# More idle products ahead of the main phase, and another order of its first full slot

**Profile.** The page is one execution under the profiler, slowest core; times in us unless marked ns, Lnnn a source line. Parts: engine busy times, 40 slices in busy tenths (PEclk is TensorE's granted clock), DMA queues, the critical chain, the costliest instruction groups (busy, mean ns, idle before and its releaser), DMA issues. The chain is left out here.

```text
span 828.9 us, 15400 instructions; the slowest of 8 cores (822.6 to 828.9 us)
## 1 busy us (share of the span) xinstructions
PE 735.5 (89%) x3902; PEld 521.1 (63%) x3902; DVE 650.6 (78%) x4405; ACT 335.7 (41%) x1065; POOL 202.0 (24%) x709
## 2 busy tenths in 40 slices
PE   8999999999999999768587558799999999999897
PEld 5666666666777777455544435467766766776485
DVE  7899999999999999997999866653675477546514
ACT  2445444444444444481825003443343334433321
POOL 3455555554444444230300000000000000000000
PEclk9999999999999999886868679999999999999999
DMA  9500000000000000010200021000003000200101
GB/s 169 125 2 2 2 2 2 2 2 2 2 2 2 2 2 2 1 51 1 102 1 0 1 66 30 0 1 1 0 1 96 1 2 30 66 1 1 47 1 49
DMA packets 11218, 18.05 MB, mean 22 GB/s; under 512 B 2441, under 2 KB 3075, under 8 KB 11131
## 3 DMA queue, kind: packets, MB, share of 16 engines
q1 hardware_dynamic: 11131, 17.07, 7.9%
HBM read 13.14 MB, written 3.93 MB: 21 GB/s over the span
## 5 line engine op out<-in xcount | busy, mean ns | idle before, releaser
L62 PE MATMUL hh_warm<-idle 128*128 128x256 bf16 x646 | 118.2, 288 | 0.0
L62 PEld LDWEIGHTS hh_warm<-idle 128*128 128x128 bf16 x646 | 57.0, 103 | 18.6 <-issue 0.8
L367 ACT ACTIVATE y_scaled<-hh_y,off_and_ab_inv 120x119 f32<-120x119 f32 (+58 forms) x118 | 36.8, 311 | 74.4 <-DVE junk_y L502 74.4
L652 DVE SCALAR_TENSOR_TENSOR pivot_table<-q_inv,fold_noff,pivot_table 120x12 f32<-120x12 f32 (+1 forms) x354 | 64.5, 224 | 0.0
L273 PE MATMUL hh_matrix<-u_row,vn_row 1*120 1x120 f32 x236 | 55.9, 317 | 8.3 <-DVE u_row L522 5.5
L1427 POOL TENSOR_TENSOR rs<-ve,half_power 120x1 f32<-120x1 f32 x16 | 8.8, 550 | 223.3 <-DVE ve L1767 223.3
L359 ACT ACTIVATE hh_c_norm<-hh_c_s,half_power 120x1 f32<-120x1 f32 x118 | 34.8, 295 | 63.7 <-DVE junk L468 63.7
L649 DVE RECIPROCAL q_inv<-pivot_table 120x12 f32<-120x12 f32 (+1 forms) x354 | 59.6, 209 | 0.1
L273 PEld LDWEIGHTS hh_matrix<-u_row,vn_row 1*120 1x120 f32 x236 | 33.9, 181 | 39.1 <-DVE u_row L522 39.1
L193 POOL TENSOR_TENSOR qt<-qt,q_add 120x120 f32<-120x120 f32 x118 | 53.2, 451 | 14.0 <-ACT q_add L377 7.8
L257 PE MATMUL hh_y<-mat_a,hh_c_xcol 120*120 120x120 f32 x236 | 55.9, 320 | 0.4 <-POOL hh_c_xcol L201 0.4
(11 more groups left out here) (486 smaller groups left out, 2078.2 us busy)
## 6 DMA issues: line engine op xcount, KB each, us to landing
front_x<-in_x SPq DMA_DIRECT2D x1, 3840.0 KB, 23.9
x<-in_x SPq DMA_DIRECT2D x16, 240.0 KB, 4.5
out<-x SPq DMA_DIRECT2D x16, 240.0 KB, 2.6
raw<-in_L_gnn_W_lang SPq DMA_DIRECT2D x1, 1024.0 KB, 6.9
raw<-in_L_gnn_W_grav SPq DMA_DIRECT2D x1, 1024.0 KB, 5.4
raw<-in_L_gnn_W_O SPq DMA_DIRECT2D x1, 1024.0 KB, 5.6
raw<-in_L_gnn_W_V SPq DMA_DIRECT2D x1, 1024.0 KB, 8.2
w<-in_L_gnn_W SPq DMA_DIRECT2D x2, 256.0 KB, 24.1
```

What stands on the lines that cost most here:

```text
L62: nc.tensor.matmul(bank[:, 0:WARM_COLUMNS], idle[:, 0:P], idle[:, 0:WARM_COLUMNS], start=True, stop=True)
L367: A(ys[:, rest], ps_y[0:N, rest], ACT.Copy, scale=pair_inv[:, 0:1]).then_inc(hh["ys"], 1)
L652: V.scalar_tensor_tensor(table[:, i, part[g]], qinv[g][:, 0:per], fold_e2[:, i - 1:i], table[:, i, part[g]], ALU.mult, ALU.add).then_inc(s ...
```

**Old kernel.**

| what | before |
|---|---|
| median of two timed runs | 846.56 us (839.66 and 853.47) |
| profiled execution, its time | 831.0 us |
| its span on the slowest core | 828.9 us |
| busy: PE, DVE, ACT, POOL | 735.5, 650.6, 335.7, 202.0 us |
| mean granted TensorE clock, this core | 0.949 |
| granted clock, 480 to 484, 484 to 488 us | 0.72, 0.50 |
| granted clock, 500 to 532 us | 1.00 |
| stats, mv, ve, rs, sh of graph 2 ahead of the maxima of graph 3 | 530.95 to 532.87 us |
| maxima of graph 3 (DVE L1739 x2) | from 532.79 us, 1.28 us |
| exponentials (ACT L1631), then hid (ACT L1621) | from 533.51, at 535.32 us |
| first graph, PE L1470 and L1473 | 2.07 and 1.78 us |
| second graph, PE L1470, L1473 on the chain | 1.13, 0.86 us |
| sign product, PE L349 | 0.76 us, from 487.50 |

**Computes.**

```python
# x [128, 120, 512], adj [120, 120]
h = relu(layernorm(x))
# layer 0: eigenvectors of the normalized Laplacian, then a non-local block per graph
_, U = eigh(Ln(adj))
agg = einsum('vn,bvd->bnd', U, h)
out = relu(agg @ W1 + b1) @ W2 + b2
g, phi = maxpool2(conv(out, g_w)), maxpool2(conv(out, ph_w));  theta = conv(out, th_w)
y = softmax(theta @ phi) @ g
z = batchnorm(conv(y, wo_w)) + out
x = x + einsum('nv,bvd->bnd', U, z) + z
# layer 1: cosine and distance kernels between the nodes of a graph
h = relu(layernorm(x))
K = w * K_cosine(h @ W_lang.T, adj) + (1 - w) * K_gauss(h @ W_grav.T, adj)
x = x + (K @ (h @ W_V.T)) @ W_O.T
```

**Change tried.**

`WARM_SOLVES` goes from 40 to 76, `WARM_TAIL` from 12 to 18, `WARM_END` from 4 to 6; 12 idle products are new behind the product with `zl` (`WARM_SIGNS`) and 14 ahead of the transposes of `prob` in slot 1 of the first body (`WARM_ENTRY`). In slot 0 of that body stage 0 of the new quad now stands ahead of stage 4 of the old one on every engine, so that ScalarE makes `hid` ahead of the exponentials. The statistics of graph 2 move on VectorE from the end of the opening to behind the maxima of graph 3, still ahead of the scaling.

```diff
--- before.py
+++ after.py
@@ -48,7 +48,8 @@
 
 
 WARM_COLUMNS = 256
-WARM_SOLVES, WARM_TAIL, WARM_END, WARM_LAST = 40, 12, 4, 12
+WARM_ENTRY = 14
+WARM_SOLVES, WARM_SIGNS, WARM_TAIL, WARM_END, WARM_LAST = 76, 12, 18, 6, 12
 
 
 def count_rows(wide):
@@ -342,6 +343,7 @@
             pe.wait_ge(hh["qt"], STEPS)
             nc.tensor.matmul(ps_a[0:N, 0:N], zl[:, :], qt[:, :], start=True, stop=True).then_inc(s_tp, 1)
 
+            warm_products(nc, keep.idle, ps_c, WARM_SIGNS)
             pe.wait_ge(s_hot_end, 1)
             warm_products(nc, keep.idle, ps_c, WARM_TAIL)
             pe.wait_ge(s_tail, 3)
@@ -1386,11 +1388,11 @@
                     body(QUADS + 1, 1, False, False, True)
                 return run
 
-            def stages(slot, first, second):
+            def stages(slot, first, second, third=True):
 
                 i, c = slot // HALF, slot % HALF
                 behind, ahead = [(i - 1, HALF + c)] * (first if i else second), [(i, c)] * first
-                return ahead + behind if c in AHEAD_FIRST else behind + ahead
+                return ahead + behind if c in AHEAD_FIRST or (slot == 0 and not third) else behind + ahead
 
             @block.sync
             def _(sp):
@@ -1433,7 +1435,7 @@
 
                 def body(t, par, first, second, third):
                     for slot in range(SLOTS):
-                        for i, s in stages(slot, first, second):
+                        for i, s in stages(slot, first, second, third):
                             if s == 7:
                                 scale(t, par, i)
                         if second and "diag_l" in vector_steps(slot):
@@ -1602,7 +1604,9 @@
 
                 def body(t, par, first, second, third):
                     for slot in range(SLOTS):
-                        for i, s in stages(slot, first, second):
+                        for i, s in stages(slot, first, second, third):
+                            if slot == 1 and s == 5 and not third:
+                                warm_products(nc, keep.idle, rot[2], WARM_ENTRY)
                             layer1(t, par, i, s, first)
                         for p, part in parts_in(slot, second, third):
                             layer2(p, part, t)
@@ -1884,14 +1888,15 @@
                         if i:
                             layer1(0, 0, i - 1, 6)
                     layer1(0, 0, QUAD - 2, 7)
-                    layer1(0, 0, QUAD - 2, "stats")
 
                 def body(t, par, first, second, third):
                     for slot in range(SLOTS):
-                        for i, s in stages(slot, first, second):
+                        for i, s in stages(slot, first, second, third):
                             layer1(t, par, i, s)
                             if s == 4 and first and second and VECTOR_SLOT["both"] == slot:
                                 layer2("both", t)
+                            if s == 4 and slot == 0 and not third:
+                                layer1(0, 0, QUAD - 2, "stats")
                             if s in LATER_STEP:
                                 layer1(t, par, i, LATER_STEP[s])
                         for p in complete_in(slot, second, third):
```

**After the run.** The edit hardly moved the run time (-0.48%).

The changed kernel takes 829.73 us (median of 43 executions), the one before 834.03 us (median of 42, the first two among them); the ratio is 0.9952, with a 95% interval of 0.9936 to 0.9969. By the ratio that is 4.0 us less. In 12 of the 43 (835.38 us or more) the granted clock of two or four cores was held down, and in nine of the 42 by their times (839.3 us or more); the medians of the others are 827.87 and 833.70 us, 5.8 us apart. 842 us was forecast, in 833 to 850: the difference came nearly as forecast, the level did not.

The account below looks back on a forecast made before the run. The bound was taken as a chain hopping between TensorE, VectorE and ScalarE, with TensorE's clock often at 1.2 GHz; 2.35 + 2.0, about 4.4 us off 846.56, gave 842 us, range 833 to 850.

Parts of the forecast that it names:

- The level: Whole kernel: 846.56 us taken as the time before the change, from which 4.4 us came off to give 842.
- the scaled prob comes earlier: First full slot: with the maxima ahead of the statistics, the scaling starts only 0.85 us earlier.
- The forecast for this stretch: First full slot: the end of the eight transposes goes from 538.95 to about 536.9, a gain of 2.0 us.
- The 14 idle products ahead of the transposes of prob: First full slot: they bridge TensorE's wait, so the products behind run at 0.9 us instead of 1.71.
- The output product leaves the path: First full slot: with hid ahead of the exponentials, the output product is off the path; no size of its own.
- The idle products through solves and signs: Start of the main phase: a held clock gains 2.0 us on the first graph's products, 0.35 on the sign product.
- The way to the other side: Start of the main phase: clock falls anyway, 36 products end at 484.5, sign product 5.3 us late, about 850 us.

**Why the difference was forecast well and the time was not.**

**The level.** The forecast took 846.56 us, the median of two executions, as what the kernel before takes, and subtracted 4.4. That step failed: the base of the sum was mis-sized. The profiled execution beside it had taken 831.0 us, and the two lay 13.8 us apart; 42 executions have a median of 834.03 us, 12.5 us lower. 834.03 less 4.4 is 829.6, and 829.73 was measured. Of the disagreement the forecast made a wide range, 833 to 850 us, around the wrong number, and did not ask which of the numbers was undisturbed. The profiled execution, which lay among the lowest of what followed, was left out of the level. That the difference came near 4.4 is luck in part, as its two terms erred in opposite ways (below); and in the executions without held cores it was 5.8 us, more than the sum of the stretches, for which no run gives the reason.

**The main cause of the gain** of 4.0 us is the place of the statistics of graph 2 on VectorE. They had stood ahead of the maxima that all of the first slot waits for. With their move alone, the stretch from the phi product of the last graph of quad 0 to that of the first of quad 1 fell from 20.04 us (median of the cores) to 17.34; with the whole change it is 17.55. On one chip and in executions without held cores, that move alone took 4.2 us off the kernel and the whole change 4.5 (medians of six and of three). The stretch gains in two ways: the scaled prob comes earlier, and the products behind it are no longer run at half clock, as TensorE's clock no longer falls ahead of them. On core 4, from the last graph's phi product to the reciprocal of the row sums, it was 13.50 us (522.04 to 535.54) and is 12.58 (520.32 to 532.90): 0.92 us, where 0.85 was forecast. The rest, 1.6 us of the median 2.5, is the clock. Two comparisons bear this out: on core 2 of the kernel before, whose clock did not fall, the stretch was 18.49 us, 0.93 more than with the change; and with the new order but no idle products there, it was 17.56 us where the clock held and 19.1 where it fell.

**The forecast for this stretch** was 2.0 us and it measured 2.5. The size was read on one core, 4, where it came as 2.2; the eight cores of the kernel before spread from 18.49 to 21.08 us, and their median was there to be read.

**The 14 idle products ahead of the transposes of prob** were credited with the clock. That is half true. With them and the new order the full clock held on all 20 cores that were not at 0.81 (whole change twice, and once without the products added to solves and signs). Without them, with the new order in place, the stretch was still 17.56 us on 8 of 16 cores and 18.9 to 19.1 on the rest. They seem to be needed only because hid was moved ahead too: this puts the output product before TensorE's wait and leaves one gap of 2.62 us. With the statistics moved alone and hid left behind the exponentials, the gaps were 1.51 and 0.63 us, and all eight cores of the one profiled execution kept the full clock with no idle product added. The early hid also costs 0.2 us, since its small product with u goes ahead of the scores. In the old order the 14 products do harm: all idle products without the new order made the stretch 21.17 us, 1.1 us more than before, and the kernel no faster (ratio 0.9998).

**The output product leaves the path**, as forecast: true of the chain, but it was no gain of the early hid. With the statistics moved alone it also ended before prob was scaled.

**The idle products through solves and signs** (36 more, then 12 new and 6 more) were forecast at 2.35 us. The step is the right one (they fit into the wait, ending 2.55 us ahead of the transpose of z, and the first graph's wide products went from 2.07 and 1.78 us to 1.12 and 1.02), but it was over-sized. The forecast had the 36 fill 3.9 us of a wait of 5.0, at 107 ns each; on core 4 they filled 2.5, as the clock rose sooner (0.97 in 472 to 476 us, 0.63 before). The 107 ns is what one took at 1.00 (33 in 3.52 us, 476 to 480 us), though half of the 228 ns that it was said to come from is 114. From the sign product to the phi product of the second graph, the 32 cores of four profiles with the old counts take 13.2 us on average, between 11.5 and 15.7; the 28 cores of four with the new counts take 11.66, since on 7 of them the clock still fell (12.8 to 13.0). That is 1.5 us, and the sign product itself comes 0.14 us later, as the 30 products ahead of it run into it. So 1.4 us, not 2.35; where the clock held it was 2.0 less 0.14. Whole kernels agree, though their intervals overlap: with the new order and without the 14 products, the solver's products move the gain from 2.2 to 3.4 us. The forecast of 4.4 came near the measured 4.0 because this term was too large (by 0.95 us) while the other was too small (2.0 against 2.5).

**The way to the other side**, that the clock would fall and the added products would queue ahead of the signs for 5.3 us, did not come: the sign product is at most 0.3 us late on any core at the full clock.

The Trainium skill, page "TensorE: Matmul & The Clock Gate", section "What's actually happening", says that "the default state is throttled, and activity releases the throttle". The traces agree in both places where the wait was filled: the granted clock was 0.57 in 492 to 496 and in 536 to 540 us before the change, and 1.00 in both after it.

**What to carry to other kernels.**

Where a stage waits for a maximum, look on that engine for work with a later reader that stands ahead of it; moving such work behind cost nothing here, and it gave back the clock of the products behind the wait too. Look then where it stands: behind the maxima the statistics seem still to hold the scaling up, by up to 0.65 us, and a place behind the scaling was not tried. Try the order before idle products: these pay only if TensorE is done with its real work by then, and a real product that parts a long wait in two may do their work (eight cores of one execution). Take the level of a forecast from undisturbed executions, and a stretch that hangs on the clock from all cores, not from one.

**What the runs showed of the hardware.**

The same program meets the clock differently from core to core and execution to execution. In one execution with the new order and no idle products there, two cores waited 2.62 us in front of the same transposes; one ran them in 1.09 us, the other in 1.62, at 0.62. Over the profiles without idle products there, the clock fell on 7 of 8 cores with a wait of 3.2 us, on 8 of 16 with one of 2.6, and on none of 8 with two of 1.51 and 0.63. A term that is all clock is a share of cores and not a fixed price.

There is a third granted level besides 1.2 and 2.4 GHz, 0.81. Windows of core 7 after the change (columns as above):

```profile
420.00:424.00 4.00, 4.00 (x11) 1.78 (x10) 4.00 (x31) 0.60 (x1) 0.00 (x0) 0.97 0.00 0
424.00:428.00 4.00, 3.09 (x7) 1.13 (x7) 4.00 (x31) 1.08 (x2) 0.00 (x0) 0.81 0.00 0
428.00:432.00 4.00, 4.00 (x9) 1.47 (x7) 4.00 (x31) 0.21 (x1) 0.00 (x0) 0.81 0.00 0
...
464.00:468.00 4.00, 4.00 (x22) 3.21 (x22) 2.97 (x15) 0.00 (x0) 0.00 (x0) 0.53 0.00 0
468.00:472.00 4.00, 4.00 (x33) 3.31 (x32) 3.49 (x13) 0.00 (x0) 0.00 (x0) 0.81 0.00 0
...
560.00:580.00 20.00, 20.00 (x87) 16.51 (x87) 6.74 (x17) 7.24 (x18) 0.55 (x1) 0.81 0.00 1
580.00:600.00 20.00, 19.54 (x100) 14.31 (x100) 11.10 (x28) 5.47 (x16) 1.56 (x2) 0.98 0.00 1
```

From 424 us to about 582 us, cores 6 and 7 were granted 0.81 wherever they were not at half clock, and they ended near 834 us, the six other cores of the same profile at 819.9 to 825.1. The page named above, section "Seeing it yourself", describes a peak-current limit of 13/16 of the clock, 81%, that takes a whole die. The value agrees; the extent does not, as cores 4 and 5 of that die stood at 1.00 from 488 us on, while cores 6 and 7 had 0.81 until 582.

It is tempting to lay this on the added products. They did not set it off: the level stood at 0.81 from 424 us on, over 40 us ahead of the first added product, in a part of the program that the change leaves alone, and on cores 4 and 5 of the second profile of the whole change it also came in 424 to 428 us. It differs with the chip, too: of 31 executions of the kernel before on one chip, none had just two neighbouring cores held back (a mean clock under 0.94; in two a whole die was), while on another seven of 13 had a pair or more of cores at 0.91 to 0.93. Whether the change makes it last longer or come more often stays open.
